# A four-layer graph network: weighting the rows of layer 1's sum on ScalarE, and making layer 3's table inside the last dense round

**Profiler page.** How to read it: one execution, slowest core, us unless ns; L and a number is a source line. 1 busy time by engine, 2 the same in 40 slices (tenths; PEclk the granted TensorE clock), 3 DMA queues, 4 the chain that set the end, 5 groups by cost and what they waited for, 6 DMA issues and landing times. The chain is left out here.

```text
span 9575.4 us, 238056 instructions
## 1 busy us (share of the span) xinstructions
PE 7694.8 (80%) x57908; PEld 6931.7 (72%) x57909; DVE 6697.5 (70%) x21652; ACT 2774.4 (29%) x9024; POOL 5308.3 (55%) x5451
## 2 busy tenths in 40 slices
PE   0058888888477777777758879999996999999998
PEld 0047777777366666666647779999994999999997
DVE  5368888888688888888879933333334777777776
ACT  0035555555233333333312200000001333333332
POOL 3667777777277777777736500000003777777775
PEclk7589999999699999999979989999996999999999
DMA  3222222222277777778734367777772555555554
GB/s 108 88 69 58 57 58 58 57 58 59 59 243 244 243 243 239 242 244 245 240 99 118 105 235 293 292 294 295 293 271 73 127 126 125 125 125 124 125 125 95
DMA packets 1260623, 1526.40 MB, mean 159 GB/s; under 512 B 655927, under 2 KB 877545, under 8 KB 1259659
## 3 DMA queue, kind: packets, MB, share of 16 engines
q1 hardware_dynamic: 1011581, 1170.82, 37.3%
q0 software_dynamic: 189072, 284.89, 14.1%
q10 hardware_dynamic: 59904, 69.89, 2.1%
HBM read 1087.74 MB, written 437.13 MB: 159 GB/s over the span
## 5 line engine op out<-in xcount | busy, mean ns | idle before, releaser
L988 POOL DMA_INDIRECT l3rows<-table,l3idx x1664 | 1599.5, 961 | 2419.6 <-ACT l3columns L971 1854.5
L1747 POOL DMA_INDIRECT node_rows<-table,l1idx x1664 | 1617.4, 972 | 723.5 <-issue 505.9
L988 POOL DMA_INDIRECT l0rows<-x,l0idx x1456 | 1451.0, 997 | 486.5 <-issue 438.9
L1683 PE MATMUL psum<-l1place_rows,l1lane_rows 128*128 128x196 f32 x6656 | 1513.6, 375 | 0.1
L1593 DVE TENSOR_SCALAR l1lane_rows<-iota,l1columns 128x128 f32<-128x128 f32 x3328 | 1203.4, 362 | 193.7 <-PE psum L1683 188.6
L1683 PEld LDWEIGHTS psum<-l1place_rows,l1lane_rows 128*128 128x128 f32 x6656 | 1152.5, 206 | 99.2 <-issue 24.9
L1594 DVE TENSOR_SCALAR l1place_rows<-l1codes,l1columns 128x196 f32<-128x196 f32 x3328 | 1075.5, 323 | 0.0
L1728 ACT COPY acc<-psum 128x392 f32 x1664 | 716.3, 492 | 1069.0 <-PE psum L1683 933.8
L944 DVE TENSOR_TENSOR acc<-acc,psum 128x128 f32 (+1 forms) x3328 | 842.6, 253 | 229.7 <-PE psum L2118 5.4
L1681 PE MATMUL psum<-l1zeros 128*128 128x1 bf16 x1664 | 289.7, 174 | 605.8 <-DVE l1place_rows L1594 324.7
L2139 ACT ACTIVATE l3relu<-psum,b_edge 128x512 f32<-128x512 f32 x416 | 285.9, 687 | 1529.3 <-PE psum L2083 1529.3
(11 more groups left out here) (394 smaller groups left out, 16172.0 us busy)
## 6 DMA issues: line engine op xcount, KB each, us to landing
dr_adj<-d_adj SPq DMA_DIRECT2D x147, 3136.0 KB
d_adj<-acc SPq DMA_DIRECT2D x832, 392.0 KB
d_rows<-node_rows ACTq DMA_DIRECT2D x416, 164.0 KB
l1s_rows<-d_rows SPq DMA_DIRECT2D x416, 164.0 KB
l0dist<-d_ew SPq DMA_DIRECT2D x416, 128.0 KB
l1dst_all<-d_dst SPq DMA_DIRECT2D x104, 512.0 KB
l3dst_all<-d_dst SPq DMA_DIRECT2D x416, 128.0 KB
l3pre<-ea SPq DMA_DIRECT2D x1664, 32.0 KB
```

Source lines behind the costliest of these rows:

```text
L988: nc.gpsimd.indirect_dma_start(g[:, q, k, 0:cols], None, table, bass.IndirectOffsetOnAxis(ap=idx[:, q, k:k + 1], axis=0)).then_inc(gathere ...
L1683: last = nc.tensor.matmul(m.psum[:, bass.ds(up_to(at[2 + k], 5 * 512 + WCOLS), WCOLS)], lane[:, e, k, :], spot[:, e, k, :], start=False, s ...
L1747: nc.gpsimd.indirect_dma_start(rows[:, q, k, 0:D + 2], None, m.table1, bass.IndirectOffsetOnAxis(ap=idx[:, h, at:at + 1], axis=0)).then_in ...
```

**Starting point.**

| what | value |
|---|---|
| time, median of 3 (lowest to highest) | 9572.59 us (9567.66 to 9579.31) |
| profiled execution: its own time, and its span | 9577.19 us, 9575.4 us |
| mean granted clock of TensorE | 0.934 |
| PE (matmul) busy | 7694.8 us, 80% |
| DVE (VectorE) busy | 6697.5 us, 70% |
| ACT (ScalarE) busy | 2774.4 us, 29% |
| POOL (GpSimd) busy | 5308.3 us, 55% |
| one copy of 128x64 on ScalarE (L614), from its start to its end | 212 ns |
| one copy of 128x4 on ScalarE (L971) in layer 1's sum | about 190 ns |
| one activation of 128x256 on ScalarE (L2150) | 383 ns |
| one group of the table loop, first copy to next group's first copy | 13.45 us (7292.01 to 7305.45) |

**Task.**

```python
# layer 1 (attention): the weighted sum of messages, per destination
msg = (z[src] + e) * alpha[:, None]
out = segment_sum(msg, dst) + x
# layer 2: three rounds of propagation with fixed edge weights w
for _ in range(3):
    x = segment_sum(w[:, None] * x[src], dst)
# after layers 1 and 2
x = layernorm(x_in + x)
# layer 3: the node part of an edge's message, then its edge part
m1 = relu(x[src] @ W_node1 + b_node1) @ W_node2
eh_new = 0.8 * eh + 0.2 * (x[src] * x[dst] @ W_ue)
m2 = relu(eh_new @ W_edge1 + b_edge1) @ W_edge2
out = segment_sum(tanh(m1 * m2 @ W_comb), dst) + x
```

**Change tried.** In layer 1's sum, ScalarE multiplies the rows by their weights (four multiplications of 128x82 per unit, into a tile of its own with four slots), VectorE makes the four one-hot matrices of a unit without weights in one operation over 128x512, and GpSimd has no part in it. In layer 2, the first two blocks of the matrix are loaded during the node stage of layer 1, with the two slots held outside. In the third round the residual sum, the layer norm and layer 3's two node products run per group of seven blocks between the blocks of the round, and the table's rows are stored from there; the two stages behind the round are gone, except for what the last group needs. The loop over blocks, six to a turn and one more, becomes 8 blocks, a loop of two turns of 14, and 13 blocks, in each round. The old stages' code is cut below.

```diff
@@ -45,6 +45,9 @@
 QW = QF * P + 2
 L1W = D + 2 + ED
 GROUP = 7
+HEAD, BODY, LOOPS = GROUP + 1, 2 * GROUP, 2
+LN_AT = GROUP
+STORE_AT = GROUP + 4
 WIN = 4
 WINDOWS = NPAD // WIN
 WCOLS = WIN * BLOCKS
@@ -535,86 +538,258 @@
             sp.wait_ge(s_early_out, 16)
 
 
+def dense_blocks():
+
+    return ((0, HEAD, None), (HEAD, BODY, LOOPS), (HEAD + BODY * LOOPS, BLOCKS - HEAD - BODY * LOOPS, None))
+
+
+def dense_load(nc, m, sp, block, slot):
+    at = block * (8 * P)
+    rows = m.d_adj[at:at + 8 * P, :] if isinstance(block, int) else m.d_adj[bass.ds(at, 8 * P), :]
+    sp.dma_start(m.adj[:, slot, :].rearrange("p (g c) -> p g c", g=8),
+                 rows.rearrange("(g p) c -> p g c", p=P)).then_inc(m.adj_came[slot], 16)
+
+
 def dense_rounds(nc, m):
 
 
-    SLOTS = 2
-    BODY = 6
+
     W = 8 * 4 * WCOLS
+    GD = GROUP * D
+    HALF = BLOCKS * D
     with ExitStack() as ctx:
         sb = lambda name, shape: ctx.enter_context(nc.sbuf_tensor("dr_" + name, shape, fp32))
-        adj = sb("adj", [P, SLOTS, W])
         laid = [m.xb[:, :], sb("laid", [P, W])]
-        s_sum, s_copied, s_laid = (m.sem("dr_" + n) for n in ("sum", "copied", "laid"))
-        came = [m.sem(f"dr_came{q}") for q in range(SLOTS)]
-        HALF = BLOCKS * D
-        tables = [m.xs, m.acc[:, 0:HALF], m.acc[:, HALF:2 * HALF], m.acc[:, 0:HALF]]
+        mean, var, dev = (sb(n, [P, GROUP]) for n in ("mean", "var", "dev"))
+        b1 = sb("b_node1", [H, 1])
+        tables = [m.xs, m.acc[:, 0:HALF], m.acc[:, HALF:2 * HALF]]
+        part, sq = m.ewS[:, 0:GD], m.ewS[:, GD:2 * GD]
+        w1, w2, e1 = m.ewS[0:D, 2 * GD:2 * GD + H], m.ewS[:, 2 * GD + H:2 * GD + 2 * H], m.ewS[0:D, 2 * GD + 2 * H:2 * GD + 3 * H]
+        xT, e1pad = m.binS[0:D, 0:GROUP * P], m.binS[:, GROUP * P:(GROUP + 1) * P]
+        r, ueT = m.ew2S[:, 0:GROUP * P], m.ew2S[0:D, GROUP * P:(GROUP + 1) * P]
+        y = [m.scoreS[:, g * GD:(g + 1) * GD] for g in range(2)]
+        out = m.weightS[:, 0:GROUP * (D + H)].rearrange("p (b w) -> p b w", w=D + H)
+        came = m.adj_came
+        (s_sum, s_copied, s_laid, s_in, s_zero, s_mixed, s_v, s_arg, s_dev, s_ln, s_xs, s_t, s_xT, s_h, s_r, s_m, s_o,
+         s_st) = (m.sem("dr_" + n) for n in
+                  ("sum", "copied", "laid", "weights_in", "zeros", "mixed", "vec", "variance", "deviation", "normalized",
+                   "nodes_kept", "turned", "turned_copied", "hidden", "relu", "rows_ready", "rows_copied", "stored"))
+        halves = ((0, 4), (4, GROUP))
+        bank = lambda n: m.ps[0][n % 2]
         block = ctx.enter_context(nc.Block())
 
-        def number(first, i):
+        def number(r, b, i):
+
+            first = r * BLOCKS + b
             return first if i is None else i * BODY + first
 
-        def each_block(eng, body, before=None):
+        def stretch(eng, body, before=None):
 
             for r in range(ROUNDS):
                 if r and before:
                     before(r)
-                with eng.Fori(0, BLOCKS // BODY) as i:
-                    for j in range(BODY):
-                        body(r, i * BODY + j, r * BLOCKS + j, i)
-                body(r, BLOCKS - 1, r * BLOCKS + BLOCKS - 1, None)
+                for lo, count, turns in dense_blocks():
+                    if turns is None:
+                        for b in range(lo, lo + count):
+                            body(r, b, None)
+                    else:
+                        with eng.Fori(0, turns) as i:
+                            for b in range(lo, lo + count):
+                                body(r, b, i)
+
+        def group_at(r, b, i, offset):
+
+            if r < ROUNDS - 1 or b < offset or (b - offset) % GROUP:
+                return None
+            first = (b - offset) // GROUP
+            return first if i is None else i * (BODY // GROUP) + first
+
+        def cols(t, g):
+            return t[:, g * GD:(g + 1) * GD] if isinstance(g, int) else t[:, bass.ds(g * GD, GD)]
 
         @block.sync
         def _(sp):
-            def load(r, b, first, i):
-                sp.wait_ge(s_laid, done(number(first, i), SLOTS))
-                at = b * (8 * P)
-                rows = m.d_adj[at:at + 8 * P, :] if i is None else m.d_adj[bass.ds(at, 8 * P), :]
-                sp.dma_start(adj[:, first % SLOTS, :].rearrange("p (g c) -> p g c", g=8),
-                             rows.rearrange("(g p) c -> p g c", p=P)).then_inc(came[first % SLOTS], 16)
-
-            each_block(nc.sync, load)
+            def load(r, b, i):
+                after = b + 2
+                if after < BLOCKS or r < ROUNDS - 1:
+                    sp.wait_ge(s_laid, done(number(r, b, i)))
+                    at = after % BLOCKS if i is None else i * BODY + after
+                    dense_load(nc, m, sp, at, (r * BLOCKS + b) % 2)
+                g = group_at(r, b, i, STORE_AT)
+                if g is not None:
+                    store(g)
+
+            def store(g):
+                sp.wait_ge(s_o, g + 1)
+                at = g * GROUP * P
+                rows = m.table3[at:at + GROUP * P, :] if isinstance(g, int) else m.table3[bass.ds(at, GROUP * P), :]
+                sp.dma_start(rows.rearrange("(b p) w -> p b w", p=P), out).then_inc(s_st, 16)
+
+            sp.dma_start(w1, m.L3_gnn_W_node1).then_inc(s_in, 16)
+            sp.dma_start(b1[:, :], m.L3_gnn_b_node1.rearrange("(d o) -> d o", o=1)).then_inc(s_in, 16)
+            sp.dma_start(w2, m.L3_gnn_W_node2).then_inc(s_in, 16)
+            sp.dma_start(e1, m.L3_gnn_W_edge1).then_inc(s_in, 16)
+            sp.dma_start(m.be1[:, :], m.L3_gnn_b_edge1.rearrange("(d o) -> d o", o=1)).then_inc(s_in, 16)
+            sp.dma_start(m.we2[:, :], m.L3_gnn_W_edge2).then_inc(s_in, 16)
+            sp.dma_start(m.wcomb[:, :], m.L3_gnn_W_comb).then_inc(s_in, 16)
+            sp.wait_ge(s_zero, 1)
+            sp.dma_start(e1pad[0:D, :], m.L3_gnn_W_edge1).then_inc(s_in, 16)
+            sp.dma_start(ueT[:, D:P], m.ueT).then_inc(s_in, 16)
+            stretch(nc.sync, load)
+            store(BLOCKS // GROUP - 1)
+            sp.wait_ge(s_st, 16 * (BLOCKS // GROUP + 1))
 
         @block.vector
         def _(v):
-            def lay(r, b, first, i):
-                n = number(first, i)
-                turn = first // SLOTS + 1 if i is None else i * (BODY // SLOTS) + (first // SLOTS + 1)
-                v.wait_ge(came[first % SLOTS], turn * 16)
+            def lay(r, b, i):
+                first = r * BLOCKS + b
+                n = number(r, b, i)
+                turn = first // 2 + 1 if i is None else i * (BODY // 2) + (first // 2 + 1)
+                v.wait_ge(came[first % 2], turn * 16)
                 v.wait_ge(s_sum, done(n, 2))
                 nc.vector.tensor_copy(
                     laid[first % 2].rearrange("p (h g d) -> p g h d", g=8, d=4 * WIN),
-                    adj[:, first % SLOTS, :].rearrange("p (g h d) -> p g h d", g=8, d=4 * WIN)).then_inc(s_laid, 1)
-
+                    m.adj[:, first % 2, :].rearrange("p (g h d) -> p g h d", g=8, d=4 * WIN)).then_inc(s_laid, 1)
+                if r == 0 and b == 2:
+                    v.wait_ge(s_mixed, 1)
+                    nc.vector.tensor_scalar(m.wmix[:, :], m.ps[1][3][:, 0:H], 0.2, None, ALU.mult).then_inc(s_v, 1)
+                    v.wait_ge(s_v, 1)
+                    nc.vector.scalar_tensor_tensor(m.wmix[:, :], e1pad, 0.8, m.wmix[:, :], ALU.mult, ALU.add)
+                for offset, stage in ((LN_AT, normalize), (LN_AT + 2, copy_turned), (LN_AT + 4, copy_rows)):
+                    g = group_at(r, b, i, offset)
+                    if g is not None:
+                        stage(g, (b - offset) // GROUP)
+
+            def normalize(g, first):
+                ours = y[first % 2]
+                wide = lambda t: t.rearrange("p (b d) -> p b d", d=D)
+                step = Ticks(s_v, g, 7)
+                step.n = 1
+                then = lambda ins: v.wait_ge(s_v, step(ins))
+                v.wait_ge(s_copied, done(g * GROUP + ((ROUNDS - 1) * BLOCKS + GROUP - 1)))
+                then(nc.vector.tensor_tensor(ours, ours, cols(m.xs, g), ALU.add))
+                then(nc.vector.tensor_reduce(mean[:, :], wide(ours), AX.X, ALU.add))
+                then(nc.vector.tensor_scalar(mean[:, :], mean[:, :], 1.0 / D, None, ALU.mult))
+                then(nc.vector.tensor_tensor(wide(ours), wide(ours), bc_last(mean[:, :], D), ALU.subtract))
+                then(nc.vector.tensor_tensor(sq, ours, ours, ALU.mult))
+                then(nc.vector.tensor_reduce(var[:, :], wide(sq), AX.X, ALU.add))
+                nc.vector.tensor_scalar(var[:, :], var[:, :], 1.0 / D, 1e-5, ALU.mult, ALU.add).then_inc(s_arg, 1)
+                v.wait_ge(s_dev, g + 1)
+                then(nc.vector.reciprocal(dev[:, :], dev[:, :]))
+                v.wait_ge(s_xs, g + 1)
+                nc.vector.tensor_tensor(wide(part), wide(ours), bc_last(dev[:, :], D), ALU.mult).then_inc(s_ln, 1)
+
+            def copy_turned(g, first):
```

(182 more changed lines are left out.)

102 lines of the change are left out of this document (removed).

**Predicted.** The prediction took VectorE to bound layer 1's sum, with TensorE the floor after the change; 66 + 10 + 84 = 160 us less gave 9412 us, range 9365 to 9480.

**Outcome.** New time over old: 0.9883, so faster.

The kernel with the change takes 9458.26 us (median of four runs, 9452.58 to 9464.90) against 9570.12 us before (median of four, 9556.85 to 9579.31): the ratio is 0.9883, with a 95% interval of 0.9871 to 0.9895, about 112 us less. The forecast was 9412 us, 160 us less; the measured time lies in the upper part of its range.

What follows compares the result with a forecast made beforehand.

Steps and rivals of the forecast that it cites:

- 66 us in layer 1's sum: Layer 1's sum: 416 units, each 0.16 us shorter, make 66 us less.
- 10 us by early loads of the matrix: Start of the dense rounds: early loads remove most of the first copy's 12.14 us wait, 10 us less.
- 84 us for the moved stages: Behind the third round: 132 us before layer 3's edges shrink to a tail; with products added to the rounds, net 84 us.
- The tail: Behind the third round: the last group's norm of seven blocks, three products, copies and a store stay, about 19 us.
- the groups' products add 29 us to TensorE: Third round: six groups' products add about 4.9 us each at full clock; norm and copies hide under 10.94 us of matmuls.
- longer straight-line code: Dense rounds: longer straight-line code could stall TensorE and take part of the gain back; no size given.
- 1.34 us a unit: Layer 1's sum after the change: 1.34 us per unit, with two banks and both engines nearly full.
- the rate of before: Layer 1's sum before the change: 1.50 us per unit, from 200 GpSimd one-hots in 300 us, 1.46 of them VectorE's.
- about 600 were forecast: Layer 1's sum: VectorE's one operation on 512 columns takes about 0.6 us, at the squares' rate of 3424 ns for 3136.
- the 1.2 to 1.28 that were forecast: Layer 1's sum: VectorE's time per unit falls from 1.46 to about 1.2 to 1.28 us.
- TensorE becomes the floor: Layer 1's sum: once VectorE's time falls, TensorE's 1.26 us per unit becomes the floor.
- the forecast's way to a slower kernel: Layer 1's sum: ScalarE's multiplications not overlapping, 1.9 us per unit, 166 us more there, 9645 us; slower given 0.03.

**Why the prediction was right in direction and 46 us too low.**

The kernel became 112 us faster for the reason that was forecast: the work behind the dense rounds went into the last round, and layer 1's sum became shorter. Three terms made the forecast of 160 us less: 66 us in layer 1's sum, 10 us by early loads of the matrix, and 84 us for the moved stages (113 saved behind the rounds, 29 given back inside them). Two were mis-sized: the sum gave 50 us, and the moved stages 54.

**The main cause: the stages behind the dense rounds.** Before, a residual sum, a layer norm and a loop of seven groups stood alone for 130.3 us, with TensorE at about half its clock (granted clock 0.51 in that stretch). With the change 24.0 us are left, the last group's norm, products and store: 106.3 us less, where the forecast had 113. The tail was taken as 19 us. TensorE waited there for the last group's norm and copies, its mean granted clock was 0.64 behind the rounds' 1.00, and the last group's products took 3.25, 3.35 and 3.20 us for 1.74, 1.77 and 1.78 inside the round, which is 4.5 of the 5 us that the tail took longer. The two stretches by windows (busy us and count of each engine, then the granted clock):

```profile
7193.20:7323.40 130.20, 59.99 (x177) 39.56 (x177) 44.75 (x50) 12.43 (x23) 0.00 (x0) 0.51 0.13 39
```

```profile
7173.80:7197.80 24.00, 9.80 (x32) 7.02 (x32) 10.43 (x15) 2.17 (x6) 0.00 (x0) 0.64 0.08 29
```

**What the rounds give back: 52 us, not 29.** The forecast step was that the groups' products add 29 us to TensorE and the rest hides under the blocks' matmuls. That is what happened: 5.2 us a group, 31 us, and no other engine held a block up. The step that failed is that the sum gave the rounds no other cost. Each round now has a loop of two turns of 14 blocks in place of eight turns of six, and behind its one jump back TensorE lost 6.9, 7.4 and 8.0 us, 22 us together: 16 us in which it stood still, and 6 us at a lower clock behind that (granted clock 0.50 at first, then 1.00 again). With loops of 6 blocks in the first two rounds their two gaps were gone (9446.1 us); with all 147 blocks as straight-line code all three were gone, the rounds took 1644.3 us, 31.0 more than before, and the kernel 9436.6 us. The forecast had named longer straight-line code as what could stall TensorE, without a term for it; it was the reverse, straight-line code ran with no wait of over 0.3 us and the jump back over a long body was dear. By the packets, the second turn's code was brought anew: the profile's queue of instructions moved 138 packets, though straight-line code of all 147 blocks needed only 130 and the loops of 6 blocks before only 32.

The Trainium skill, page "Runtime: NRT & Kernel Launch", section "Instruction fetch mechanics", says that instructions are fetched ahead in sequence and that a taken branch whose target is not in the engine's current window must wait until it has been fetched; it gives TensorE's store as 128 KiB, 2048 instructions. The runs agree with that size, if each record is an instruction: a block shows 98 matmul and 98 weight-load records, so that 6 blocks are 1176, which ran with no gap of over 0.3 us at the jump, and 14 blocks are 2744, which cost 5.9 to 10.8 us a jump in the profiles. They do not agree with a window of two pages, of 256 instructions each by the same section, which the 6 blocks would have overrun too.

**Layer 1's sum: 50 us less, not 66.** The forecast for the sum after the change was good: 1.34 us a unit against 551.0 / 416 = 1.32 measured. That was in part luck, since it was TensorE's 1.26 us a unit with something added by judgement, and TensorE's busy time came out at 1.13 (174.28 us over 154 units) with waits that the forecast did not name. The step that failed is the rate of before. It was read as 1.50 us a unit from a window of 300 us whose last 11 us lay behind the end of the stage; inside the stage it was 1.42 us, and over the whole stage 600.8 / 416 = 1.44. With the sum alone put back as it was, the kernel took 9509.5 us, so the 50 us are the sum's own. That kernel also has GpSimd's one-hots back; how much of the 50 us is VectorE's single operation and how much GpSimd's absence, no run separates. The one-hot operation over 512 columns took 685 ns from start to end, where about 600 were forecast from an instruction over 3136 columns that took 3424 ns; by these two an estimate is 1.04 ns a column and 150 ns fixed, most of which a rate from the long one leaves out. It hardly showed, as neighbouring instructions overlap: VectorE's busy time was 1.23 us a unit (189.37 us over 154), inside the 1.2 to 1.28 that were forecast. The forecast that TensorE becomes the floor is borne out in part: with a quarter of ScalarE's multiplications left out the sum stayed at 550.8 us, with a quarter of the one-hots left out it took 538.0, and with both 541.2, while TensorE's gap of 0.8 to 0.9 us in each turn of eight units stayed. So ScalarE does not set the pace and VectorE holds a small part of it; that TensorE with its waits sets the rest is left over by exclusion, as no run gave TensorE less to do. That ScalarE's new work might set the pace, the forecast's way to a slower kernel, was ruled out by its multiplications overlapping: 351 ns each from start to end, but four in 1.12 us.

The Trainium skill, page "ScalarE: Activation LUTs", section "What ACT_TABLE_LOAD costs", gives about 280 ns + 0.833 ns a column for an instruction with one operand read per partition, and an overlap of about 93 ns between neighbours; worked out for 82 columns that is an estimate of 348 ns, and 255 ns from start to start. The trace agrees: 351 ns, and 1.12 us for four.

**The early loads: 11 us less, forecast 10.** The first two blocks of the matrix are now loaded during layer 1's node stage. The wait of 12.14 us for the first of them is gone, and the rounds begin 79.5 us behind the end of the sum for 90.8. This is read from the two traces; no run had the early loads alone.

**What to carry to other kernels.**

Moving a serial stage between the blocks of a matmul loop gave back 106 of its 130 us here, less the 31 us that its products add to the bounding engine. When doing so forces a longer loop body, look at the block behind each jump: here a loop of 14 blocks cost about 6 us or more a jump, and one of 6 blocks or none at all cost 0.3 us or less. When a rate is taken from a window, make sure that the window lies wholly inside the stage; here 11 us at its edge made 1.50 us a unit out of about 1.44, some 23 of the 66 us that were forecast for the stage.

**What the runs showed of the hardware that was not expected.**

Straight-line code of 147 blocks ran at 10.94 us a block, with no wait of TensorE over 0.3 us, while a jump back over 14 blocks cost 5.9 to 10.8 us. Part of that is a gap (4.2 us in one block), and the rest is the clock: behind the gap the same matmuls took 13.64 us for 11.11, with a granted clock of 0.50 in their first 4.5 us and 1.00 in their last 6.9.

The engine with the most busy time need not set the pace, nor need the one that a wait names: ScalarE was busy for 96% of a stretch of layer 1's sum, yet 23 us less of its work in 200 moved nothing, and TensorE's gap was put down to ScalarE in one kernel (0.88 us) and to VectorE in two others (0.88 to 0.90 us).
